# Three PSUM slots for the tiles of a projection, and a routing stage with its norm and logits several quads ahead

**Trace summary.** One profiled execution on the slowest core, in us unless ns is written; L12 is line 12 of the kernel. 1 busy time (PEld: TensorE's weight loads), 2 busy tenths in 40 slices (PEclk: granted clock), 3 DMA queues, 4 the chain that ended last, 5 costly groups with the idle time before them and its releaser, 6 DMA issues.

```text
span 2037.8 us, 29060 instructions
## 1 busy us (share of the span) xinstructions
PE 1829.7 (90%) x8486; PEld 1452.8 (71%) x8486; DVE 1773.0 (87%) x2326; ACT 1452.1 (71%) x2566; POOL 681.8 (33%) x439
## 2 busy tenths in 40 slices
PE   6455558999668999999999999999999999999998
PEld 4333335666446888888888888778888888888887
DVE  8435548887587999999999999989999999999997
ACT  2135547888226888888888888778888888888886
POOL 4250005665112333333333333323333333333330
PEclk9967769999658999999999999999999999999999
DMA  7410000000122333333333323323333333333331
GB/s 211 140 42 1 1 0 1 0 0 1 29 96 85 115 118 129 122 110 129 123 109 129 126 105 129 128 80 127 129 109 122 129 110 122 129 114 118 129 116 49
DMA packets 105257, 191.47 MB, mean 94 GB/s; under 512 B 13558, under 2 KB 86246, under 8 KB 88550
## 3 DMA queue, kind: packets, MB, share of 16 engines
q1 hardware_dynamic: 103166, 186.77, 26.5%
q0 software_dynamic: 2048, 4.20, 0.7%
HBM read 179.40 MB, written 11.53 MB: 94 GB/s over the span
## 4 chain that ended last, share of the span: by engine, by line
PE 69%; DVE 0%; issue 0%; ACT 0%; DVEq 0%; ACTq 0%
PE f_ps_h L1850 11%; PE f_ps_h L1851 11%; PE f_ps_h L1852 11%; PE f_ps_y L1861 11%; PE f_ps_y L1863 11%; PE f_ps_y L1862 11%; PE f_ps_y L1876 0%; DVE s_lo L1806 0%; DVE scaled L1800 0%; PE f_ps_h L1887 0%; ACT act_out L1761 0%; DVE h L1824 0%; ACT y_t L1785 0%; DVEq L1682 0%; PE f_ps_h L1832 0%
## 5 line engine op out<-in xcount | busy, mean ns | idle before, releaser
L1761 ACT ACTIVATE act_out<-f_ps_h,b_t 128x512 f32<-128x512 f32 x1024 | 649.5, 686 | 257.4 <-PE f_ps_h L1852 257.4
L1800 DVE TENSOR_TENSOR scaled<-act_out,c_row 128x1024 f32<-128x1024 f32 x512 | 752.1, 1469 | 43.3 <-ACT act_out L1761 42.7
L1806 DVE TENSOR_TENSOR s_lo<-scaled,s_hi 128x1024 fp32r<-128x1024 f32 x512 | 672.2, 1313 | 0.1
L1769 ACT ACTIVATE s_hi<-scaled 128x1024 fp32r<-128x1024 f32 x512 | 542.1, 1059 | 2.3 <-DVE scaled L1800 1.5
L1664 POOL CAST w_hi<-w_raw 128x512 fp32r<-128x512 f32 x128 | 200.6, 1567 | 910.0 <-PE f_ps_y L1863 898.2
L1850 PE MATMUL f_ps_h<-x_hi,w_hi 128*128 x1024 | 399.8, 390 | 2.2 <-DVE h L1824 1.5
L1861 PE MATMUL f_ps_y<-s_hi,w_hi 128*128 128x512 f32 x1024 | 398.7, 389 | 3.0 <-DVE s_lo L1806 3.0
L1851 PE MATMUL f_ps_h<-x_lo,w_hi 128*128 x1024 | 399.3, 390 | 0.0
L1852 PE MATMUL f_ps_h<-x_hi,w_lo 128*128 x1024 | 399.2, 390 | 0.0
L1863 PE MATMUL f_ps_y<-s_hi,w_lo 128*128 128x512 f32 x1024 | 398.4, 389 | 0.0
L1862 PE MATMUL f_ps_y<-s_lo,w_hi 128*128 128x512 f32 x1024 | 398.4, 389 | 0.0
(11 more groups left out here) (219 smaller groups left out, 1581.1 us busy)
## 6 DMA issues: line engine op xcount, KB each, us to landing
c_row<-comb_rows SPq DMA_DIRECT2D x128, 1024.0 KB, 4.8
w_raw<-in_w SPq DMA_DIRECT2D x256, 128.0 KB, 4.2
by_slot<-b_zeros SPq DMA_DIRECT2D x1, 3072.0 KB, 13.6
b_gauss_s<-by_slot SPq DMA_DIRECT2D x12, 256.0 KB, 5.8
mixed_rows<-b_mixed SPq DMA_DIRECT2D x12, 256.0 KB, 2.6
out<-h SPq DMA_DIRECT2D x8, 256.0 KB, 4.6
cent<-in_centers SPq DMA_DIRECT2D x1, 1536.0 KB, 6.9
neg_prec<-in_logvar SPq DMA_DIRECT2D x1, 1536.0 KB, 10.8
```

Of the source, the lines that this page charges most:

```text
L1761: last = act.activation(act_out[:, r % 2, c, :], ps_h[:, r % 2, c, :], ACT.Gelu, bias=b1_t[:, c, bass.ds(e, 1)])
L1769: act.activation(s_hi[:, r % RING], scaled[:, r % RING], ACT.Copy).then_inc(hi_ready, 1)
L1800: dve.tensor_tensor(scaled[:, r % RING], act_out[:, r % 2], c_row[:, k, g * GT:(g + 1) * GT].unsqueeze(1).broadcast_to([P, HC, GT]), ALU.m ...
L1806: dve.tensor_tensor(s_lo[:, r % RING], scaled[:, r % RING], s_hi[:, r % RING].bitcast(F32), ALU.subtract).then_inc(lo_ready, 1)
```

**Timings so far.**

| what | value |
| --- | --- |
| time, median of 3 | 2038.62 us (2037.29 to 2040.27) |
| the profiled execution | 2039.54 us, span 2037.8 us |
| TensorE busy | 1829.7 us, 90% |
| VectorE busy | 1773.0 us, 87% |
| ScalarE busy | 1452.1 us, 71% |
| GpSimd busy | 681.8 us, 33% |
| `front`: first read of h by VectorE, last reciprocal | 111.77 us, 293.56 us |
| `route`: first instruction of VectorE, last | 526.12 us, 613.90 us |
| experts: first product with the routing weights | 624.00 us |

**Computes.**

```python
# projection of the attention (x is the layer norm of h)
c_q = _rms(x @ W_DQ, q_ln_w)
q = concat(c_q @ W_UQ, rope(c_q @ W_QR))        # 8 heads of 64
c_kv = _rms(x @ W_DKV, kv_ln_w)
k = concat(c_kv @ W_UK, rope(x @ W_KR))         # 2 heads of 64
v = c_kv @ W_UV
q, k = _rms(q, q_head_norm_w), _rms(k, k_head_norm_w)
v_res = x @ W_VR                                # goes through W_O into h
# router of the experts (x is the layer norm of the new h)
probs = softmax(x @ router_w + router_b)        # 64 experts
top_w, top_idx = top_k(probs, 42)
top_w = softmax(top_w)
comb = zeros(N, 64).at[rows, top_idx].set(top_w)
h1 = gelu(einsum('td,edh->teh', x, w1) + b1)
out = einsum('ted,te->td', einsum('teh,ehd->ted', h1, w2) + b2, comb)
```

**Change tried.** In `front` the four small PSUM tiles are put into two banks, and the two banks that come free give `ps_rkv` and `ps_q` a third slot each. Products are reported per tile and not per pair; a pair waits for the residual of one tile fewer; the residual is added before the rotation; the squares are one ScalarE instruction from the rotated tile in SBUF, with four buffers, and come two tiles later; the order of the calls on each engine is new. In `route` the loops are unrolled, the norm goes to ScalarE and three quads ahead, and the logits two quads ahead. ScalarE subtracts the maximum, sums the exponentials and weighs the chosen ones as parts of its instructions, tile by tile. Nothing of what is computed is left out.

Cut to its core, first `front`:

```diff
+    SLOTS_OF = 3
...
+        ps_xkv = ctx.enter_context(nc.psum_tensor("p_ps_xkv", [P, 512], F32))
+        ps_cqs = ctx.enter_context(nc.psum_tensor("p_ps_cqs", [P, 512], F32))
+        ps_rkv = ctx.enter_context(nc.psum_tensor("p_ps_rkv", [P, SLOTS_OF, 512], F32))
+        ps_q = ctx.enter_context(nc.psum_tensor("p_ps_q", [P, SLOTS_OF, 512], F32))
...
-                    act.wait_ge(products, n // 2 + 1)
+                    act.wait_ge(products, n + 1)
...
-                    after(act, head_sums, n - 1)
-                    act.activation(qk[:, t, 0:HEADS, :], q_all, ACT.Copy)
+                    act.activation(qk[:, t, 0:HEADS, :], ps_q[:, b, :].rearrange("p (n d) -> p n d", d=HD), ACT.Copy)
...
-                    act.activation(sq[:, b, 0:HEADS, :], q_all, ACT.Square)
-                    act.activation(sq[:, b, HEADS:NH, 0:DN], k_nope, ACT.Square, scale=rms_of)
-                    act.activation(sq[:, b, HEADS:NH, DN:HD], k_rope, ACT.Square)
...
+
+            def square(n):
+                if in_range(n, TILES):
+                    act.wait_ge(roped, n + 1)
+                    after(act, head_sums, n - 3)
+                    act.activation(sq[:, n % 4], qk[:, tile_of(n)], ACT.Square).then_inc(squared, 1)
...
             for s in range(QUADS + 2):
                 first = (s - 1) * QUAD
-                copy_x(s)
                 copy_tile(first)
                 copy_tile(first + 1)
-                copy_c(s)
+                copy_x(s)
+                square(first - 2)
+                square(first - 1)
                 root_x(s + 1)
                 copy_tile(first + 2)
+                copy_tile(first + 3)
+                copy_c(s)
+                square(first)
+                square(first + 1)
+                norm_x(s + 1)
                 root_kv(s)
-                copy_tile(first + 3)
-                norm_x(s + 1)
                 root_heads(s - 2)
...
-                    dve.wait_ge(tile_copied, n + 1)
-                    dve.tensor_reduce(hs[:, n // QUAD % 2, ORDER[n % QUAD], :], sq[:, n % 2], AX.X, ALU.add
+                    dve.wait_ge(squared, n + 1)
+                    dve.tensor_reduce(hs[:, n // QUAD % 2, ORDER[n % QUAD], :], sq[:, n % 4], AX.X, ALU.add
...
                     dve.wait_ge(tile_copied, n + 1)
+                    dve.scalar_tensor_tensor(out=h[:, t, :], in0=h[:, t, :], scalar=rsum[:, t:t + 1],
+                                             in1=ps_rkv[:, n % SLOTS_OF, RES_AT], op0=ALU.mult, op1=ALU.add
+                                             ).then_inc(res_added, 1)
...
-                    mark(dve.tensor_tensor(turned_cos[:, b], x, cos, ALU.mult))
-                    dve.scalar_tensor_tensor(out=h[:, t, :], in0=h[:, t, :], scalar=rsum[:, t:t + 1],
-                                             in1=ps_rkv[:, b, RES_AT], op0=ALU.mult, op1=ALU.add
-                                             ).then_inc(res_added, 1)
-                    settle()
-                    mark(dve.tensor_tensor(x, turned_cos[:, b], turned_sin[:, b], ALU.add))
-                    sum_up(n)
+                    link(dve.tensor_tensor(turned_cos[:, b], x, cos, ALU.mult))
+                    dve.tensor_tensor(x, turned_cos[:, b], turned_sin[:, b], ALU.add).then_inc(roped, 1)
...
             deviations(0)
             for s in range(QUADS + 2):
                 first = (s - 1) * QUAD
-                statistics(s + 1)
                 rotate(first)
                 rotate(first + 1)
+                statistics(s + 1)
+                sum_up(first - 2)
+                sum_up(first - 1)
+                head_means(s - 2)
+                rotate(first + 2)
+                rotate(first + 3)
                 deviations(s + 1)
+                sum_up(first)
+                sum_up(first + 1)
                 latent_means(s)
-                rotate(first + 2)
                 latent_rms(s)
-                rotate(first + 3)
                 head_rms(s - 2)
-                head_means(s - 1)
             settle()

...
             def turn_x(q):
                 if in_range(q, QUADS):
                     pe.wait_ge(x_normed, q + 1)
-                    after(pe, x_copied, q)
+                    after(pe, c_copied, q)
...
                 if in_range(q, QUADS):
                     pe.wait_ge(x_copied, q + 1)
-                    after(pe, c_copied, q)
+                    after(pe, kv_mean_ready, q)
...
-                    pe.matmul(ps_ckv[:], w["latent"][:, C_KV:C_KR], x_t[:, q % 2], start=True, stop=True
+                    pe.matmul(ps_xkv[:], w["latent"][:, C_KV:C_KR], x_t[:, q % 2], start=True, stop=True
...
                     pe.wait_ge(c_copied, q + 1)
-                    after(pe, kv_mean_ready, q)
...
-                    after(pe, res_added, n)
+                    after(pe, res_added, n + 2 - SLOTS_OF)
...
-                        last = pe.matmul(ps_rkv[:, m, RES_COLS:RES_COLS + KV_COLS], ckv_t[:, b, at], w["kv"][:],
-                                         start=True, stop=True)
-                    last.then_inc(products, 1)
+                        pe.matmul(ps_rkv[:, slot, 0:RES_COLS], x_t[:, b, at], w["latent"][:, W_RES], start=True,
+                                  stop=True)
+                        pe.matmul(ps_rkv[:, slot, RES_COLS:RES_COLS + KV_COLS], ckv_t[:, b, at], w["kv"][:],
+                                  start=True, stop=True).then_inc(products, 1)

             for s in range(QUADS + 1):
...
+                pair(first)
                 turn_x(s)
-                pair(first)
+                pair(first + 2)
                 latents(s)
-                pair(first + 2)
```

`route`, its new lines (the old ones are in the kernel above):

```diff
+                if in_range(q, QUADS):
+                    act.wait_ge(ln_ready, 1)
+                    after(act, turned, q - 1)
+                    for k in range(QT):
+                        t = q * QT + k
+                        last = act.activation(xn[:, q % 2, k, :], h[:, t, :], ACT.Identity, scale=rstd[:, t:t + 1],
+                                              bias=shift[:, t:t + 1])
+                    last.then_inc(normed, 1)
...
+            def first_exps(q):
+                if in_range(q, QUADS):
+                    b = q % 2
+                    act.wait_ge(max_ready, q + 1)
+                    for k in range(QT):
+                        last = act.activation(e1[:, b, k, :], ps_l[:, b, k * EXPERTS:(k + 1) * EXPERTS], ACT.Exp,
+                                              bias=neg_max[:, b, k:k + 1], accum_out=s1[:, b, k:k + 1])
+                    last.then_inc(exp_one, 1)
+
+            def second_exps(q):
+                if in_range(q, QUADS):
+                    b = q % 2
+                    act.wait_ge(p_ready, q + 1)
+                    for k in range(QT):
+                        last = act.activation(e2[:, b, k, :], neg_p[:, b, k, :], ACT.Exp, scale=-1.0,
+                                              bias=neg_r1[:, b, k:k + 1])
+                    last.then_inc(exp_two, 1)
+
+            def weigh(q):
+                if in_range(q, QUADS):
+                    b = q % 2
+                    act.wait_ge(r2_ready, q + 1)
+                    after(act, comb_turned, q - 1)
+                    for k in range(QT):
+                        last = act.activation(comb[:, b, k, :], top[:, b, k, :], ACT.Copy, scale=r2[:, b, k:k + 1])
+                    last.then_inc(comb_ready, 1)
...
+            norm(0)
+            copy_x(0)
+            norm(1)
+            first_exps(0)
+            copy_x(1)
+            second_exps(0)
+            norm(2)
+            for s in range(QUADS + 2):
+                first_exps(s + 1)
+                copy_x(s + 2)
+                weigh(s - 1)
+                norm(s + 3)
+                copy_comb(s - 2)
+                second_exps(s + 1)
...
+            dve.reciprocal(rstd[:], root[:]).then_inc(ln_step, 1)
+            dve.wait_ge(ln_step, 1)
+            dve.scalar_tensor_tensor(out=shift[:], in0=mv[:, :, 0], scalar=-1.0, in1=rstd[:], op0=ALU.mult,
+                                     op1=ALU.mult).then_inc(ln_ready, 1)
...
+            def maximum(q):
+                if in_range(q, QUADS):
+                    b = q % 2
+                    dve.wait_ge(logits, q + 1)
+                    dve.tensor_reduce(neg_max[:, b], ps_l[:, b, 0:QT * EXPERTS].rearrange("p (k e) -> p k e", k=QT),
+                                      AX.X, ALU.max, negate=True).then_inc(max_ready, 1)
+
+            mark_p, settle_p, link_p = chain(dve, p_step, 0)
+
+            def probabilities(q):
+                if in_range(q, QUADS):
+                    b = q % 2
+                    dve.wait_ge(exp_one, q + 1)
+                    link_p(dve.scalar_tensor_tensor(out=neg_s1[:], in0=s1[:, b], scalar=-2.0, in1=s1[:, b], op0=ALU.mult,
+                                                    op1=ALU.add))
+                    link_p(dve.reciprocal(neg_r1[:, b], neg_s1[:]))
```

(212 more changed lines are left out.)

32 lines of the change are left out of this document (6 added, 26 removed).

**Outcome.** Faster: a run takes 2.7% less time than it did.

The changed kernel takes 1983.34 us in the median of 4 runs (1981.52 to 1984.65), against 2039.07 us before; the ratio is 0.9727, with a 95% interval of 0.9710 to 0.9744. The profiled execution took 1982.86 us, with a span of 1981.0 us.

| stretch | before | after | difference |
| --- | --- | --- | --- |
| start to the first read of h (no code changed) | 111.77 | 108.67 | -3.1 |
| `front`, to its last reciprocal | 181.79 | 140.77 | -41.0 |
| attention (not changed) | 232.56 | 232.39 | -0.2 |
| `route`, to VectorE's first product with the routing weights in the experts | 97.88 | 85.99 | -11.9 |
| the rest of the experts (not changed) | 1413.8 | 1413.2 | -0.6 |

A forecast was written before the change was run, and what follows sets the result against it. The prediction took the order of engine hand-offs to bound the projection, and a nearly always busy VectorE the routing. 2038.6 - 43 (projection) - 21 (routing) = 1974.6; it predicted 1974 us, range 1959 to 1991.

The forecast's parts named there:

- No engine is full in the projection; its order bounds it.: Projection: hand-off order bounds the 20.55 us quad, with TensorE busy 12.19, VectorE 11.49 and ScalarE 11.66 us.
- The two slots bound the old kernel, and a third lets the next pair start early.: Projection: a tile pair fills all PSUM slots, so ScalarE waits 3.34 us and TensorE 4.04; the change removes this.
- 14.8 us a quad: Projection after the change: TensorE's 12.19 us, 1.74 for copies of the latents and 0.9 of hand-offs, down from 20.55.
- 0.9 of hand-offs: Projection: estimated us a quad for hand-offs, as the root still stands in front of later ScalarE copies.
- 43 us from the projection: Projection: 46 us gained over eight quads, less 3 us for the later squares of the last quad.
- not 46: Projection: the us that eight shorter quads were to gain, before the loss for the last quad's squares.
- the later squares: Projection: squares moved behind the copies were to cost 3 us at the last quad.
- 10.0 us a quad of the routing become 7.2, with VectorE as the bound: Routing: VectorE, nearly always at work, loses about 2.5 us of operations, and earlier logits take its waits away.
- ScalarE's forecast 6.3 us a quad: Routing: ScalarE's 2.34 us a quad plus sixteen new small instructions at an estimated 0.25 us each, close behind VectorE.
- 21 us from the routing: Routing: 22 us gained over eight quads, less 1 us of start.
- The way to a slower kernel, ScalarE's fixed order stalling both stages: Both stages: ScalarE's waits make each quad about 0.5 us longer, giving 2047 us; chance of slower 0.02.

**Why the prediction held, and which of its terms were off.**

The forecast was 1974 us, 64 us below the kernel before; the kernel took 1983.34 us, 55.7 us below. The main cause of the 55.7 us is the shorter loop of hand-offs in the projection: with the changed projection and the old routing the kernel took 1995.98 us, 42.3 us less than before. Within that loop the largest single part that was tried is the squares: put back among ScalarE's copies, three instructions a tile, they gave 21.9 us away (2005.21 us). The rest of the projection's gain belongs to the reports by tile, the residual ahead of the rotation and the new order of the calls; these were not taken apart.

- *No engine is full in the projection; its order bounds it.* Right. A quad fell from 20.55 to 16.28 us with 12.34, 12.00 and 10.99 us of work on TensorE, VectorE and ScalarE.
- *The two slots bound the old kernel, and a third lets the next pair start early.* This step failed. With two slots and all else as changed the kernel took 1977.85 us, 5.5 us under the change itself and in any case not slower, and a quad took 14.92 us in its trace. The wait for a residual that the prediction started from, 4.04 us a quad before, was real, and it was only half of TensorE's idle time: the other half, 4.32 us a quad before the turn, for a norm that ScalarE made behind the copy of the fourth tile, was left out of the prediction. It is gone in the changed kernel. With two slots a wait for a residual is still there (2.19 us in the quad looked at), and the kernel is no slower for it. Whether a third slot alone would have helped in the old order was not run. The Trainium skill, page Perfetto Trace Analysis, section Optimization Strategy, says that the same gap repeating on the engine that should be full can mean too few buffers. Here such a gap repeated in each quad, and in the new order the added buffer gave nothing.
- *14.8 us a quad: TensorE's 12.19, 1.74 for copies of the latents and, by an estimate that no row gave, 0.9 of hand-offs.* Mis-sized: 16.28. TensorE's work measured 12.34, and its waits 3.94 us (3.37 before the products that add up the squares of the latents, 0.57 for a residual) in place of 2.64. Two things were missing. The root, a small ScalarE instruction that stands in front of the third and fourth copy, was named, but not followed to the rotations and statistics of VectorE that it waits for: moved behind those copies, it gave 12.7 us (1970.63 us), the clock's part in it included. And TensorE's work was taken as fixed. After 3.37 us of waiting these sums and the pair behind them ran at a granted clock of 0.52, between 183.65 and 190.30 us, nearly all of it at the lower of the two levels, 1.2 GHz; the pair and the latents from 191.69 to 195.95 us, behind a wait of 0.57 us, ran at 1.00, 2.4 GHz. Five products a quad that nothing uses, put into that wait, held the clock at 1.00; a quad took 13.48 us, and the kernel 1968.04 us.
- *43 us from the projection.* 41.0 by the stages, and that it came so near is in part luck, as terms offset each other: the steady quads, from the first residual to the last, gave 38.5 (155.84 to 117.30 us) and not 46; the start gave 5.8 (23.75 to 17.95 us), which wasn't forecast; the later squares cost 3.3 at the end, as forecast. Of the 5.8 us, 3.2 are the first pair, which no longer waits behind the second quad's turn (from the start of the sums to the pair 5.87 us before, 2.65 after); the rest is a first residual that follows its pair sooner.
- *10.0 us a quad of the routing become 7.2, with VectorE as the bound.* The size was near, 7.53 us in the steady quads, the bound was not. It is TensorE's line of logits, two turns and a wait, at a granted clock of 0.50, as the logits alone take 4.93 us there. Without the bias product, half of the logits' products, the kernel took 1971.13 us, 12.2 us less, and a quad 6.26 us, without a wait of VectorE. ScalarE's forecast 6.3 us a quad measured 6.40.
- *21 us from the routing.* Mis-sized: 12.6 by the runs (1995.98 to 1983.34 us), 11.9 by the stages. From the first choice of experts to the last weights 18.4 us were gained (74.30 to 55.87), where 22 were forecast; the start to the first choice got 5.9 us longer (13.26 to 19.16), not 1. VectorE, which keeps its order, wants the second quad's maximum before it chooses for the first, and waits 4.71 us for those logits with the first quad's probabilities ready; the first quad's own logits came 1.5 us later too (11.49 us after the start, 9.98 before).
- *The way to a slower kernel, ScalarE's fixed order stalling both stages.* No slower kernel came of it: ScalarE is busy for 12.80 of 15.07 us in the routing, and the quads still got shorter. But one such stall is there in the projection, the root above, which waits 1.85 us for VectorE with copies behind it.

The Trainium skill, page TensorE: Matmul & The Clock Gate, section Part 1: The HAM clock gate (the "warmup" mystery), says that "the default state is throttled, and activity releases the throttle", with 1.2 and 2.4 GHz as the two rates. The traces agree: with the five products in TensorE's wait the mean granted clock from 130 to 210 us was 1.00, without them 0.77, and the same sums took 0.95 + 0.59 us in place of 1.87 + 0.99.

Open is what the third slot would give at full clock, since two slots were run only with the root in its old place and TensorE's wait unfilled. Open too is what unrolling the routing's loops gave by itself, and what the routing would take above a clock of 0.50.

**What to carry to other kernels.**

Follow the loop once around, from an instruction to its next turn, and sum what stands in it, all waits of an engine and not only the first one found: here two waits made TensorE's 8.36 us of idle time a quad. A buffer can pay only where the loop goes through the wait for it; the third slot gave nothing once the order was new (1977.85 us without it, 1983.34 us with it). When a step is run ahead, see to it that an engine with a fixed order does not ask for the later quad's data before it has done the earlier quad's work, or the start pays for it, as with the 4.71 us here. Where TensorE is short of work inside such a loop, finishing its part early can make the next part slower: with three slots it waited 3.37 us and its sums took 1.87 + 0.99 us, with two 2.32 us and 1.05 + 0.59 us.

**What the runs showed of the hardware that was not expected.**

- Work added to TensorE shortened the kernel by 15.3 us: over 130 to 210 us of the trace the mean granted clock was 1.00 with five spare products a quad, 0.77 without them.
- A sum along an exponential on ScalarE costs a read of the accumulator of its own, 0.19 to 0.21 us in the records, but overlapped: four exponentials of 64 columns with sums take 1.29 us together (493.77 to 495.06 us), four without them 1.06 us.
